# A graph-network stack on one core: when VectorE normalises and adds, and when ScalarE evicts, inside the slots of an interleaved schedule

## Chip, cores and metric

One NeuronCore of one Trainium2 chip. The metric is the device time of one execution in microseconds, as the median of several runs. All times below are microseconds (us) unless another unit stands beside them.

## The reference

Input: 128 graphs of 128 nodes, 128 features each, in float32, with a 128x128 adjacency matrix for each graph. Four layers follow each other, each added to its input and then layer-normalised over the features:

```python
x = _layernorm(x + _L0_gnn_ref(x, adj, W, bias, prelu_a))   # prelu(adj @ (x @ W) + bias)
x = _layernorm(x + _L1_gnn_ref(x, adj, weight, bias))       # adj @ (x @ weight) + bias
x = _layernorm(x + _L2_gnn_ref(x, adj, nodemask, ...))      # 5 rounds of message passing with a GRU cell
x = _layernorm(x + _L3_gnn_ref(x, adj, ...))                # 5 small graph convolutions on the first 25 nodes

def _L2_gnn_ref(...):
    A = (adj != 0).astype(x.dtype); h = x
    for l in range(5):
        m = einsum('bnd,de->bne', h, weight[l])
        agg = einsum('bij,bid->bjd', A, m)
        h = _gru_cell(agg, h, w_ih, w_hh, b_ih, b_hh)   # r, z: sigmoid; n: tanh; (1-z)*n + z*h
    return h * mask[..., None]
```

## The kernel before

The work is done in groups of 4 graphs (a 128x512 tile), 32 groups in all. Each engine has its own instruction stream, written out in Python, and the streams meet only at semaphores. Each engine executes its stream in order, so an instruction that waits holds up everything behind it on that engine.

There are three kinds of work. **A** is layers 0 and 1 with their two layer norms (steps k = 0 to 35, where step k works on several groups at once: on group k for the first product, on k-1 for the second, and so on, which the calls `has(1)` to `has(5)` ask for). **B** is the GRU layer: 160 items (32 groups times 5 message rounds), four groups ("streams") in turn, 20 items to a round over four groups. **C** is the last layer, in 8 steps.

The first 8 steps of A run alone (`ALONE`, `step_a`), and in them the weights of B are scaled, split in high and low halves, and multiplied (the functions `weights(k)` of each engine). From then on A is cut into five parts (`piece_a`, `PIECES` = 5) and one part goes into each **slot** of B (`slot_b(at, t)`, t = 0, 1, ...; `at(lag)` is the item that entered lag slots ago). So a **period** of five slots, t%5 = 0 to 4, carries one step of A, and four periods make one round of 20 slots, after which the pattern of extra work repeats. A ends at slot 139, the B items end at slot 161 or so, and C comes last. Below, "part 2 slot" is a slot with t%5 = 2, and "slot 7" of a round is t%20 = 7.

What one engine does in a slot, in the order of its stream:

- **TensorE**: the hidden-state products of gate R (L1509, L1510, L1514: three f16 matmuls of 512 columns), eight matmuls of 128 columns (L1541), the hidden products of Z and then of N, the part of A (`piece_a`), then the input products of R, I (for N) and Z. The Z product into its bank waits until the last Z was evicted (`b_z`), the N product waits until VectorE has read the last N (`b_t1`), and the last pass of R waits for the low half that VectorE wrote (`b_pl`, L1311).
- **ScalarE**: high half of the message (L872), tanh of the item before (L879, waits for L1299), high half of the next state (L890), the first sigmoid R (L904), then its part of A (`piece_a`: evictions L833, L837 and L839, L843, L846), the writes of x2 (`apply_x2`, L824), and last the sigmoid Z (L937).
- **VectorE**: L1273 (waits for the tanh), its part of A (`piece_a`), at t%5 = 2 a part of the preparation of C (`normalised`), then L1285 (here called **t1**; waits for the sigmoid R), L1292 (the new state), L1299, L1311, and in some slots L1319.
- **GpSimd**: low half of the state (L677, in slots whose item is not in message round 0), up to three 128x512 additions for items that leave B (L682, L688, L693, L701, L709), its part of A, and L723, which waits for the sigmoid Z.

GpSimd's part of A is: in part 1, the reciprocal standard deviation for layer 0 (`rstd`, L607 and L610, the latter a power on 128x4) from the mean and variance that VectorE wrote (`a_mv0`), signalled by `a_rs0`; in part 2, the sum of the relu output and x (L647), signalled by `a_xu`. VectorE's instructions L1233 need `a_rs0` and L1241 needs `a_xu`.

```python
                if part == 1 and has(2):                                             # GpSimd
                    rstd(MV0[p][:, :], VE0, RS0[p][:, :], G4, a_mv0, k - 1, a_ve0, a_rs0)
                if part == 2 and has(1):
                    pool.wait_ge(a_up, k)
                    pool.wait_ge(a_x1, k - 2)
                    nc.gpsimd.tensor_tensor(WS0[(m - 1) % 2][:, :], UP[:, :], X0[(m - 1) % 4][:, :], ALU.add)\
                      .then_inc(a_xu, 1)
```

## Time and profile before

| | |
|---|---|
| median of 3 runs | 1055.24 us (1049.76 to 1055.48) |
| the profiled execution's own time | 1055.48 us |
| its span, first to last instruction | 1053.4 us |
| TensorE busy | 965.4 us, 92% |
| VectorE busy | 885.1 us, 84% |
| ScalarE busy | 765.8 us, 73% |
| GpSimd busy | 756.0 us, 72% |
| granted TensorE clock, mean | 0.992 |

The profiled execution took 2.1 us more than its span. The first 55 us or so are A alone; the slots with both A and B reach to about 835 us; B alone goes on to about 940 us and C to the end. In the profile's rows, "idle before <- X" says what ended the idle time of an engine ahead of an instruction.

### The profile page before, as it was taken

What the parts mean: (1) busy time and instruction counts of PE and PEld (TensorE: products, weight loads), DVE (VectorE), ACT (ScalarE), POOL (GpSimd) and SP (SyncE); (2) the same over time, 40 slices, a digit from 0 to 9 for tenths busy, and PEclk for the clock granted to TensorE, in tenths of its full rate; (3) what the DMA queues carried; (4) which work ended last, traced back from release to release, by engine and by line L of the source; (5) the groups of instructions that cost most, each with busy time, mean ns of one, the idle gap of its engine ahead of it and who ended that gap; (6) DMA issues with size and microseconds to landing.
All of it is one profiled execution on the core that took longest, in us unless ns stands there. A gap on an engine that the chain in (4) does not pass through costs nothing.

```text
span 1053.4 us, 19369 instructions
## 1 busy us (share of the span) xinstructions
PE 965.4 (92%) x6010; PEld 581.9 (55%) x6010; DVE 885.1 (84%) x2190; ACT 765.8 (73%) x1319; POOL 756.0 (72%) x853
## 2 busy tenths in 40 slices
PE   6889999999999989999899999998899899989894
PEld 5755555555555555555455555555454444558783
DVE  5988889999888998899889998899888886964555
ACT  3778777777777777778777777778688787875552
POOL 3665657788787898789778888678788896975211
PEclk9999999999999999999999999999999999999997
DMA  5444336333544355433743366335533375441121
GB/s 162 113 89 91 71 76 116 81 72 69 118 106 90 61 101 102 91 70 72 127 97 81 61 116 122 73 70 102 112 71 56 69 144 80 75 80 38 32 57 31
DMA packets 295339, 90.72 MB, mean 86 GB/s; under 512 B 222448, under 2 KB 295109, under 8 KB 295237
## 3 DMA queue, kind: packets, MB, share of 16 engines
q1 hardware_dynamic: 295236, 89.49, 42.1%
q8 instruction: 48, 0.79, 0.3%
q14 instruction: 55, 0.44, 0.1%
HBM read 28.67 MB, written 8.81 MB: 36 GB/s over the span
## 4 chain that ended last, share of the span: by engine, by line
PE 50%; DVE 15%; ACT 14%; issue 12%; POOL 6%; DMA 1%; SPq 1%; POOLq 0%; DVEq 0%; ACTq 0%
PE psum L1509 11%; PE psum L1514 10%; PE psum L1510 10%; PE psum L1433 8%; ACT shared L937 4%; DVE n L1233 3%; PE psum L1541 2%; PE psum L1589 2%; PE psum L1622 2%; DVE shared L1285 2%; POOL shared L723 2%; ACT x L928 1%; DVE shared L1292 1%; DVE shared L1299 1%; PE psum L1608 1%
## 5 line engine op out<-in xcount | busy, mean ns | idle before, releaser
L723 POOL TENSOR_TENSOR shared<-shared 128x512 f32<-128x512 f32 x160 | 206.4, 1290 | 63.7 <-ACT shared L937 63.0
L1509 PE MATMUL psum<-shared,wh_hi 128*128 128x512 f16 x480 | 183.8, 383 | 47.3 <-ACT shared L937 36.1
L677 POOL TENSOR_TENSOR shared<-shared 128x512 f16<-128x512 f32 x128 | 150.8, 1178 | 87.3 <-ACT shared L890 86.5
L904 ACT ACTIVATE shared<-psum,brz,unscale 128x512 f32<-128x512 f32 x160 | 124.5, 778 | 90.5 <-PE psum L1514 88.4
L1514 PE MATMUL psum<-shared,wx_hi 128*128 128x512 f16 x480 | 182.1, 379 | 2.6 <-DVE shared L1311 2.5
L1510 PE MATMUL psum<-shared,wh_lo 128*128 128x512 f16 x480 | 182.3, 380 | 0.0
L1514 PE MATMUL psum<-shared,wh_hi 128*128 128x512 f16 x480 | 182.2, 380 | 0.0
L1509 PE MATMUL psum<-shared,wx_hi 128*128 128x512 f16 x480 | 181.9, 379 | 0.0
L1510 PE MATMUL psum<-shared,wx_lo 128*128 128x512 f16 x480 | 181.9, 379 | 0.0
L879 ACT ACTIVATE psum<-shared,nbn,nunscale 128x512 f32<-128x512 f32 x160 | 125.0, 781 | 61.4 <-DVE shared L1299 60.6
L1285 DVE SCALAR_TENSOR_TENSOR shared<-psum,bhn,shared 128x512 f32<-128x512 f32 x160 | 118.6, 741 | 38.9 <-ACT shared L904 37.8
L1311 DVE SCALAR_TENSOR_TENSOR shared<-psum,shared 128x512 f16<-128x512 f32 x160 | 109.3, 683 | 30.3 <-ACT shared L872 29.7
L937 ACT ACTIVATE shared<-psum,brz,unscale 128x512 f32<-128x512 f32 x160 | 124.1, 775 | 9.8 <-PE psum L1514 8.9
L1273 DVE SCALAR_TENSOR_TENSOR psum<-shared,psum 128x512 f32<-128x512 f32 x160 | 110.2, 689 | 13.7 <-ACT psum L879 11.7
L872 ACT ACTIVATE shared<-psum 128x512 f16<-128x512 f32 x160 | 95.3, 596 | 25.1 <-PE psum L1541 24.7
L1541 PEld LDWEIGHTS psum<-shared 128*128 128x128 f16 x1280 | 84.8, 98 | 43.8 <-DMA shared<-shared 6.9
L1299 DVE TENSOR_TENSOR shared<-psum,shared 128x512 f32<-128x512 f32 x160 | 108.7, 680 | 0.0
L1292 DVE SCALAR_TENSOR_TENSOR shared<-psum,shared 128x512 f32<-128x512 f32 x160 | 108.7, 679 | 0.1
L1509 PEld LDWEIGHTS psum<-shared,wh_hi 128*128 128x128 f16 x480 | 46.4, 97 | 111.4 <-ACT shared L937 52.9
L1541 PE MATMUL psum<-shared 128*128 128x128 f16 x1280 | 98.0, 220 | 4.9 <-DMA shared<-shared 4.7
L890 ACT ACTIVATE shared<-shared 128x512 f16<-128x512 f32 x128 | 79.9, 624 | 17.5 <-issue 13.5
L1514 PEld LDWEIGHTS psum<-shared,wx_hi 128*128 128x128 f16 x480 | 46.9, 98 | 65.8 <-DVE shared L1311 13.6
(187 smaller groups left out, 1830.6 us busy)
## 6 DMA issues: line engine op xcount, KB each, us to landing
m<-in_adj_dram SPq DMA_DIRECT2D x32, 256.0 KB, 3.2
m<-in_x_dram SPq DMA_DIRECT2D x32, 256.0 KB, 3.5
adjr<-in_adj_dram SPq DMA_DIRECT2D x32, 256.0 KB, 3.1
out_dram<-x SPq DMA_DIRECT2D x8, 768.0 KB
shared<-shared SPq DMA_TRANSPOSE x192, 3.1
out_dram<-shared SPq DMA_DIRECT2D x32, 50.0 KB
v<-in_L_gnn_W_dram SPq DMA_DIRECT2D x10, 128.0 KB, 2.4
x3q<-x SPq DMA_DIRECT2D x16, 50.0 KB
```

Source lines behind the costliest of these rows:

```text
L677: nc.gpsimd.tensor_tensor(HT_LO[s % 2], HT[s][:, :], HT_HI[s % 2], ALU.subtract).then_inc(b_htl, 1)
L723: nc.gpsimd.tensor_tensor(ZH[s % 2][:, :], ZW[s % 2][:, :], HT[s][:, :], ALU.mult).then_inc(b_zh, 1)
L879: nc.scalar.activation(C_B, RT[s % 2][:, :], ACT.Tanh, bias=nbn[:, 0:1], scale=nunscale[:, 0:1])\
L904: nc.scalar.activation(RT[s % 2][:, :], R_B, ACT.Sigmoid, bias=brz[:, 0:1], scale=unscale[:, 0:1]).then_inc(b_r, 1)
L937: nc.scalar.activation(ZW[s % 2][:, :], Z_B, ACT.Sigmoid, bias=brz[:, 1:2], scale=unscale[:, 1:2]).then_inc(b_z, 1)
L1285: nc.vector.scalar_tensor_tensor(RT[s % 2][:, :], N_B, bhn[:, 0:1], RT[s % 2][:, :], ALU.add, ALU.mult).then_inc(b_t1, 1)
L1292: nc.vector.scalar_tensor_tensor(HT[s][:, :], C_B, UP_H, ZH[s % 2][:, :], ALU.mult, ALU.add).then_inc(b_h, 1)
L1299: nc.vector.tensor_tensor(RT[s % 2][:, :], I_B, RT[s % 2][:, :], ALU.add).then_inc(b_t2, 1)
L1509: mm(dst, w_h[:, col:col + P], h[:, :], start=start, stop=False)
L1510: mm(dst, w_l[:, col:col + P], h[:, :], start=False, stop=False)
L1514: return mm(dst, w_h[:, col:col + P], lo[:, :], start=False, stop=stop)
L1541: last = mm(cols(P_B, i), cols(half, i), cols(A16[s], i), start=h == 0 and i == 0, stop=h == 1 and i == G4 - 1, skip_group_check=True)
```

## The change

The number of instructions of the parts of A stays as it was; their places in the streams change. On VectorE the normalisation of layer 0 (four `tensor_scalar`, before as two and two in parts 3 and 4, L1233) goes to part 2 as one block, through the helper `apply` (L994); the addition L1241 goes from part 4 to part 3; the statistics of layer 0 go from part 1 to part 0, and those of layer 1 from part 0 of the next step to part 4; `normalised` goes from t%5 = 2 to t%5 = 1. On ScalarE the part of A goes ahead of the sigmoid R. GpSimd's stream is the same, instruction for instruction. In the first 8 steps, the two loads of the small weights share one semaphore and TensorE waits for both in step 0, the transposes of mask and biases go from step 1 to step 0, `bias_parts(1)` and `fusion_top` change places, `gate_biases` goes from step 2 to step 6, the first two adjacency comparisons go from step 7 to step 6, and SyncE issues the loads for them and the 25x25 corner earlier.

```diff
-        w_ld_w0, w_ld_w1 = sem("w_ld_w0"), sem("w_ld_w1")
+        w_ld_misc = sem("w_ld_misc")
...
@@ SyncE
-            sp.dma_start(w0_sb[:, :], w0).then_inc(w_ld_w0, 16)
+            sp.dma_start(w0_sb[:, :], w0).then_inc(w_ld_misc, 16)
...
-            sp.dma_start(w1_sb[:, :], w1).then_inc(w_ld_w1, 16)
+            sp.dma_start(w1_sb[:, :], w1).then_inc(w_ld_misc, 16)
             sp.dma_start(fw[:, :], fusion_w.partition_broadcast(P)).then_inc(w_ld_fw, 16)
             load_a(3)
+            sp.dma_start(adj25[:, :].rearrange("s (i j) -> s i j", i=NODES),
+                         adj[:, 0:NODES, 0:NODES]).then_inc(w_ld_a25, 16)
...
-            for k in range(4, ALONE):
-                load_a(k)
             for s in range(2):
                 load_b(s, 0)
-            sp.dma_start(adj25[:, :].rearrange("s (i j) -> s i j", i=NODES),
-                         adj[:, 0:NODES, 0:NODES]).then_inc(w_ld_a25, 16)
-            for k in range(ALONE, ALONE + 2):
+            for k in range(4, ALONE + 2):
                 load_a(k)
@@ ScalarE, weights
-                if k == 1:
+                if k == 0:
                     act.wait_ge(w_tr, 1)
...
+                if k == 2:
                     act.wait_ge(w_v, W_FMX)
@@ ScalarE, slot_b
+                a = piece_of(t)
+                if a:
+                    piece_a(*a)
+                zeros(t)
                 x = at(2)
                 if x:
...
                     nc.scalar.activation(RT[s % 2][:, :], R_B, ACT.Sigmoid,
                                          bias=brz[:, 0:1], scale=unscale[:, 0:1]).then_inc(b_r, 1)
-                a = piece_of(t)
-                if a:
-                    piece_a(*a)
-                zeros(t)
@@ VectorE, weights
-            def first_adjacency():
...
                 if k == 0:
                     weights_top()
-                    fusion_top()
+                    bias_parts(1)
                 if k == 1:
                     weights_all()
-                    bias_parts(1)
+                    fusion_top()
                 if k == 2:
                     weights_scaled()
-                    gate_biases()
...
                 if k == 6:
                     message_weights((4,))
+                    gate_biases()
                     first_x()
-                if k == 7:
-                    first_adjacency()
@@ VectorE, piece_a
-                if part == 0 and has(4) and k > ALONE:
-                    p = m % 2
-                    norm(WS1[p], ST1, MV1[p], G4, a_w1, k - 3, a_bs1, a_mv1)
-                if part == 1 and has(2) and k > ALONE:
+                if part == 0 and has(2) and k > ALONE:
                     p = m % 2
                     norm(WS0[p], ST0, MV0[p], G4, a_w0, k - 1, a_bs0, a_mv0)
+                if part == 2 and has(2):
+                    p = m % 2
+                    apply(lambda i: cols(X1[(m - 2) % 4], i), WS0[p], MV0[p], RS0[p], G4, a_rs0, k - 1, a_x1)
                 if part == 3 and has(3):
...
-                if part >= 3 and has(2):
-                    p = m % 2
-                    dve.wait_ge(a_rs0, k - 1)
-                    for i in (0, 1) if part == 3 else (2, 3):
...
-                if part == 4 and has(1):
+                if part == 3 and has(1):
                     dve.wait_ge(a_un, k)
                     dve.wait_ge(a_xu, k)
...
+                if part == 4 and has(3):
+                    p = (m - 3) % 2
+                    norm(WS1[p], ST1, MV1[p], G4, a_w1, k - 2, a_bs1, a_mv1)
...
-                if t % PIECES == 2 and t >= L3_FROM:
+                if t % PIECES == 1 and t >= L3_FROM:
                     normalised(t // PIECES - L3_FROM // PIECES)
@@ TensorE, weights
                 if k == 0:
-                    pe.wait_ge(w_bias, 6)
-                    pe.wait_ge(w_ld_w0, 16)
-                if k == 1:
                     pe.wait_ge(w_ld_tr, 16 * 5)
...
+                    pe.wait_ge(w_bias, 6)
+                    pe.wait_ge(w_ld_misc, 16 * 2)
+                if k == 1:
                     pe.wait_ge(w_sc, W_TOP)
...
-                    pe.wait_ge(w_ld_w1, 16)
@@
-L3_FROM, L3_DEG, L3_AN, L3_POWS = 22, 6, 12, 14
+L3_FROM, L3_DEG, L3_AN, L3_POWS = 21, 6, 12, 14
```

VectorE's stream before, from L1273 of the part 2 slot of an early period to t1 of its part 3 slot (semaphores waited for in brackets; `n` holds X1 and WS1, `m` holds WS0):

```order
L1273 SCALAR_TENSOR_TENSOR psum<-shared,psum 128x512 [waits b_n,b_z]
L1285 SCALAR_TENSOR_TENSOR shared<-psum,bhn,shared 128x512 [waits b_hn,b_r]
L1292 SCALAR_TENSOR_TENSOR shared<-psum,shared 128x512 [waits b_q,b_zh]
L1299 TENSOR_TENSOR shared<-psum,shared 128x512 [waits b_I,b_t1]
L1311 SCALAR_TENSOR_TENSOR shared<-psum,shared 128x512 [waits b_ph]
L1273 SCALAR_TENSOR_TENSOR psum<-shared,psum 128x512 [waits b_n,b_z]
L1227 TENSOR_TENSOR n<-psum,n 128x512 [waits a_x2,a_z1]
L1233 TENSOR_SCALAR n<-m,x3q 128x128 [waits a_rs0]
L1233 TENSOR_SCALAR n<-m,x3q 128x128
L1285 SCALAR_TENSOR_TENSOR shared<-psum,bhn,shared 128x512 [waits b_hn,b_r]
```

There is nothing of A in the part 2 slot; in the part 3 slot stand the addition for layer 1 and half of the normalisation. The same stretch in the changed kernel:

```order
L1263 SCALAR_TENSOR_TENSOR psum<-shared,psum 128x512 [waits b_n,b_z]
L994 TENSOR_SCALAR n<-m,x3q 128x128 [waits a_rs0]
L994 TENSOR_SCALAR n<-m,x3q 128x128 x3
L1275 SCALAR_TENSOR_TENSOR shared<-psum,bhn,shared 128x512 [waits b_hn,b_r]
L1282 SCALAR_TENSOR_TENSOR shared<-psum,shared 128x512 [waits b_q,b_zh]
L1289 TENSOR_TENSOR shared<-psum,shared 128x512 [waits b_I,b_t1]
L1301 SCALAR_TENSOR_TENSOR shared<-psum,shared 128x512 [waits b_ph]
L1263 SCALAR_TENSOR_TENSOR psum<-shared,psum 128x512 [waits b_n,b_z]
L1223 TENSOR_TENSOR n<-psum,n 128x512 [waits a_x2,a_z1]
L1228 SCALAR_TENSOR_TENSOR m<-m,x3q 128x512 [waits a_xu,a_un]
L1275 SCALAR_TENSOR_TENSOR shared<-psum,bhn,shared 128x512 [waits b_hn,b_r]
```

The four `tensor_scalar` with their wait for `a_rs0` now stand ahead of t1 in the part 2 slot, and in the part 3 slot L1228 (L1241 of before) with its wait for `a_xu`.

ScalarE's stream before, from the tanh of a part 1 slot to its sigmoid Z:

```order
L879 ACTIVATE psum<-shared,nbn,nunscale 128x512 [waits b_h,b_t2]
L890 ACTIVATE shared<-shared 128x512 [waits b_tr0,b_hn,b_h]
L904 ACTIVATE shared<-psum,brz,unscale 128x512 [waits b_R]
L837 ACTIVATE m<-psum 128x512 [waits a_xu,a_z0]
L839 ACTIVATE m<-psum 128x512 [waits a_w0]
L937 ACTIVATE shared<-psum,brz,unscale 128x512 [waits b_Z]
```

and in the changed kernel:

```order
L879 ACTIVATE psum<-shared,nbn,nunscale 128x512 [waits b_h,b_t2]
L890 ACTIVATE shared<-shared 128x512 [waits b_tr0,b_hn,b_h]
L837 ACTIVATE m<-psum 128x512 [waits a_xu,a_z0]
L839 ACTIVATE m<-psum 128x512 [waits a_w0]
L908 ACTIVATE shared<-psum,brz,unscale 128x512 [waits b_R]
L937 ACTIVATE shared<-psum,brz,unscale 128x512 [waits b_Z]
```

The two evictions of part 1 now stand ahead of the sigmoid R (L904, now L908).

## Rows read from the trace of the kernel before

**Rows 1.** Windows, one round: us; PE, PEld, DVE, ACT, POOL busy (instructions); clock; DMA

```profile
399.44:514.18 114.74, 107.39 (x674) 61.82 (x673) 103.10 (x238) 87.28 (x149) 95.76 (x107) 1.00 0.45 91
```

**Rows 2.** Waits: engine, line, waited for, us in total, times, longest

```profile
ACT shared L904 <- PE psum L1514: 88.4, 93, 2.3
```

**Rows 3.** Timeline of the part 2 slots 2, 7, 12 and 17 of a round

```profile
396.79 0.75 DVE L1285 SCALAR_TENSOR_TENSOR shared<-psum,bhn,shared 128x512 f32<-128x512 f32 x1 [1.90 <-ACT shared L904]
397.14 1.02 POOL L610 TENSOR_TENSOR x3q<-x3q,half 128x4 f32<-128x4 f32 x1
399.64 0.38 PE L1509 MATMUL psum<-shared,wh_hi 128*128 128x512 f16 x1
...
426.11 0.75 DVE L1285 SCALAR_TENSOR_TENSOR shared<-psum,bhn,shared 128x512 f32<-128x512 f32 x1 [1.71 <-ACT shared L904]
428.44 0.38 PE L1509 MATMUL psum<-shared,wh_hi 128*128 128x512 f16 x1
429.13 1.27 POOL L723 TENSOR_TENSOR shared<-shared 128x512 f32<-128x512 f32 x1
...
454.07 0.75 DVE L1285 SCALAR_TENSOR_TENSOR shared<-psum,bhn,shared 128x512 f32<-128x512 f32 x1 [0.74 <-ACT shared L904]
455.95 1.27 POOL L723 TENSOR_TENSOR shared<-shared 128x512 f32<-128x512 f32 x1
456.39 0.38 PE L1509 MATMUL psum<-shared,wh_hi 128*128 128x512 f16 x1
...
484.10 0.38 PE L1509 MATMUL psum<-shared,wh_hi 128*128 128x512 f16 x1
485.30 1.27 POOL L723 TENSOR_TENSOR shared<-shared 128x512 f32<-128x512 f32 x1
```

**Rows 4.** Timeline of the part 3 slots that follow them

```profile
402.20 2.09 DVE L1233 TENSOR_SCALAR n<-m,x3q 128x128 f32<-128x128 f32 x2
402.93 1.28 POOL L647 TENSOR_TENSOR m<-m 128x512 f32<-128x512 f32 x1
405.69 0.38 PE L1509 MATMUL psum<-shared,wh_hi 128*128 128x512 f16 x1
...
431.47 1.27 POOL L647 TENSOR_TENSOR m<-m 128x512 f32<-128x512 f32 x1
433.97 0.38 PE L1509 MATMUL psum<-shared,wh_hi 128*128 128x512 f16 x1
...
461.38 1.27 POOL L647 TENSOR_TENSOR m<-m 128x512 f32<-128x512 f32 x1
461.93 0.38 PE L1509 MATMUL psum<-shared,wh_hi 128*128 128x512 f16 x1
...
490.40 0.38 PE L1509 MATMUL psum<-shared,wh_hi 128*128 128x512 f16 x1
```

**Rows 5.** Timeline of the part 4 slot 4, and of slot 5

```profile
409.82 1.15 POOL L709 TENSOR_TENSOR yb<-shared 128x512 f32<-128x512 f16 x1
409.87 1.65 DVE L1241 SCALAR_TENSOR_TENSOR m<-m,x3q 128x512 f32<-128x512 f32 x1
412.24 0.39 PE L1509 MATMUL psum<-shared,wh_hi 128*128 128x512 f16 x1 [1.04 <-DVE shared L1285]
414.30 0.70 DVE L1273 SCALAR_TENSOR_TENSOR psum<-shared,psum 128x512 f32<-128x512 f32 x1 [0.32 <-ACT psum L879]
...
419.00 0.69 DVE L1273 SCALAR_TENSOR_TENSOR psum<-shared,psum 128x512 f32<-128x512 f32 x1 [0.32 <-ACT psum L879]
```

**Rows 6.** Timeline, steps of A alone: four normalisations together

```profile
22.38 1.11 DVE L994 TENSOR_SCALAR n<-m,x3q 128x128 f32<-128x128 f32 x4 [0.93 <-POOL x3q L610]
```

**Rows 7.** The start: TensorE's second step; then line L438, the load of w1

```profile
9.45 0.58 PE L1431 MATMUL psum<-n 96*128 96x512 bf16 x1 [0.78 <-ACT m L775]
...
L438 SPq DMA_DIRECT2D w_sb<-in_L_gnn_weight_dram x1: 500/500/500, 9.7 to 9.7; - x1
...
DMA to landing us min/median/max: 4.2/4.2/4.2
```

More of the change, by code:

```diff
@@ L1228, in piece_a @@
                       .then_inc(a_w1, 1)
-                if part >= 3 and has(2):
-                    p = m % 2
-                    dve.wait_ge(a_rs0, k - 1)
-                    for i in (0, 1) if part == 3 else (2, 3):
-                        last = nc.vector.tensor_scalar(cols(X1[(m - 2) % 4], i), cols(WS0[p], i),
-                                                       MV0[p][:, 2 * i:2 * i + 1], RS0[p][:, i:i + 1],
-                                                       ALU.subtract, ALU.mult)
-                    if part == 4:
-                        last.then_inc(a_x1, 1)
-                if part == 4 and has(1):
+                if part == 3 and has(1):
                     dve.wait_ge(a_un, k)
```

## Prediction

> **What bounds the kernel now.** I read the windows first. In one round of 20 slots TensorE is busy for 107 of 114.7 us, VectorE for 103, GpSimd for 96 and ScalarE for 87 [rows 1]. So no engine has much room, and what decides is how they wait for each other inside a slot. A slot takes 5.7 us on average. The list of waits shows the largest one on ScalarE, 88 us in 93 waits ahead of the sigmoid R [rows 2]: idle time on an engine that has the time. TensorE's own waits stand in the timeline, and the reader should look at one point in each slot: the first of the N matmuls (a row PE L1509), since it may not start before t1 (DVE L1285) has read the last N. I call its start "N". In the four part 2 slots of a round N is at 399.64, 428.44, 456.39 and 484.10, in slots 2, 7, 12 and 17 [rows 3]. In the part 3 slots it is at 405.69, 433.97, 461.93 and 490.40 [rows 4], so that these slots take 6.05, 5.53, 5.54 and 6.30 us. In slots 2, 7 and 12 t1 ends early against N (397.54 against 399.64; 426.86 against 428.44; 454.82 against 456.39 [rows 3]): the part 2 slot has slack of 1.5 to 2 us on VectorE. In slot 4 it is the other way: TensorE waited 1.04 us for t1 [rows 5].
>
> **The change in part 2 slots: a new wait for GpSimd.** VectorE now has four `tensor_scalar` ahead of t1, and the first waits for `a_rs0`, the power L610 of GpSimd's part 1. GpSimd's stream is not changed, and it runs nearly a slot behind VectorE: L723 closes its slot and needs the sigmoid Z that closes ScalarE's. So its part 1 power ends when VectorE is already in the part 2 slot: at 398.16 in slot 2, after t1 of that slot had ended (397.54) [rows 3]. In slots 7, 12 and 17 L723 follows the power without a gap, so the start of L723 (429.13, 455.95, 485.30) marks the power's end to some 0.04 us; t1 had ended 2.3 us and 1.1 us before that in slots 7 and 12. Before the change this cost nothing, since the result was used in the next slot.
>
> The new t1 ends at: power's end + 0.1 for the signal + 1.11 for the four instructions [rows 6] + 0.75 for t1. N follows 0.05 later. If L723, ready at the same moment, gets in front of the first `tensor_scalar`, its 1.27 us comes on top, since such pairs do block each other: two L1233 took 2.09 us at 402.20, with L647 of GpSimd between 402.93 and 404.21 [rows 4], where four of the same kind take 1.11 us together [rows 6]; L1241 took 1.65 beside L709 [rows 5]. The stall of N against its place in the trace, without and with that block:
> - slot 2: 398.16 + 2.0 = 400.15, against 399.64: 0.5 us (L723 comes later there, no block).
> - slot 7: 429.17 + 2.0 = 431.15, against 428.44: 2.7, or 3.9.
> - slot 12: 455.99 + 2.0 = 458.0, against 456.39: 1.6, or 2.8.
> - slot 17: 485.34 + 2.0 = 487.35, against 484.10: 3.25, or 4.4.
>
> Together 8.1 to 11.6 us a round; I take the middle, 9.8, because the block needs GpSimd to be late, and a VectorE that waits lets it catch up.
>
> The Trainium skill ("SBUF — State Buffer", Who interferes with whom) says that VectorE and GpSimd share a port pair under an exclusive lock, and that whoever issues first keeps the other out for the whole instruction. The 2.09 and 1.65 us above agree. By that rule alone L723, which needs no signal, would go first each time, and the sum would be 11.6; if the lock were not held through an instruction it would be 8.1.
>
> **Part 3 slots: a second new wait.** L1241 moves ahead of t1 here and needs `a_xu`, GpSimd's L647 of part 2, which again runs in VectorE's part 3 slot: it ends at 404.21, 432.74 and 462.65 [rows 4]. GpSimd gets there only through a chain that begins with t1 of the part 2 slot (new state, tanh, high half, L677 or another addition, L647), and if t1 is late, so is L647. From the end of t1 to the end of L647 the trace has 6.7 us (slot 2 to 3), 5.9 (7 to 8) and 7.8 (12 to 13) [rows 3, 4]; for slot 17 to 18 I take the 5.9 of the nearest. After it come 0.05 + 0.66 (L1241 unblocked) + 0.74 for t1, 1.45 in all. So the slot takes 8.1, 7.35, 9.3 and 7.35 us instead of 6.05, 5.53, 5.54 and 6.30: +2.1, +1.8, +3.7, +1.05, together 8.6 a round. The low bound takes 0.75 off each, as ScalarE, once TensorE waits too, is less late within that chain (5.6). The high bound adds one block by an addition of 1.27 in two of the slots (11.2).
>
> **Part 4, 0 and 1 slots: what comes back.** Part 4 loses two L1233 and L1241 and gains the statistics of layer 1. A slot with the statistics takes VectorE 4.70 us (L1273 to L1273, 414.30 to 419.00) [rows 5]; slot 4 took 6.55 (N 405.69 to 412.24) [rows 4, 5]. It has L1319 too, 0.7 us, so it gains some 1.1; I take 1.1, 0.9, 0 and 0.8 for slots 4, 9, 14 and 19 (estimates: slots 14 and 19 also carry statistics of the GRU layer): 2.8 a round. Part 0 keeps its load; part 1 loses 1.26 us on VectorE, which TensorE's own work of the slot hides. `normalised` goes with the emptied slot: no cost.
>
> **ScalarE's order.** The eviction now fills the idle time ahead of the sigmoid R. Of 88 us of such idle time [rows 2] only what delays the sigmoid Z, and by it TensorE, counts. Where there is no idle time, the sigmoid R comes 0.6 us later. I take a gain of 2.1 us a round, with bounds of 0 and 3.
>
> **Start.** TensorE's second step began at 9.45. It now waits for w1 too, issued at 9.7 and landed 4.2 us later [rows 7]: 13.9, so 4.45 us late. About 1.2 us of this is given back by `gate_biases` leaving step 2, and taken again in step 6; the last steps alone are bound by VectorE, and a wait for the adjacency loads at the first slots goes. I take 3 us (1 to 5).
>
> **The sum.** A round: 9.8 + 8.6 - 2.8 - 2.1 = 13.5 us (bounds: 8.1 + 5.6 - 3 - 3 = 7.7 and 11.6 + 11.2 - 2.8 = 20). The normalisation moves for k up to 33, that is 22 periods from slot 22 on, 5.5 rounds: 74 us (42 to 110). The three periods of round 0 that have it carry no additions of the GRU layer: 3 us in all (1 to 7). With the start that is 80 us (44 to 122). The profiled execution took 1055.5, which is the median too within 0.3: 1135.5, say 1135 us. C is not touched.
>
> **Rivals.**
> 1. *Only the first wait costs.* VectorE is held at `a_rs0`, but by then GpSimd's L647 is no later than the old schedule allowed, and the part 3 slots stay nearly as they were. For it: L1233 in slot 3 already ended with L647. Against it: L647 hangs on t1 by the chain above. A round then costs 8.1 + 2 - 2.8 - 3 = 4.3, times 5.5 is 24; with the start and round 0, 1085 us (bounds 1070 to 1098).
> 2. *Every block goes against VectorE.* The four instructions stand back to back, and each meets an addition of GpSimd. For it: the pair of 2.09. Against it: after L723 GpSimd waits for VectorE and leaves the port free. 20 us a round: 1175.
> 3. *Faster.* If GpSimd's power were over before VectorE comes to it, VectorE would lose its blocked pairs (2.8 a round) and ScalarE its idle time (2.1), 27 us over the run, less the start: 1031. It decides at the point where the power ends before L1273 of the part 2 slot; in the trace it ends after t1 or near it in every class, hence a small chance.
> 4. *No difference.* The gain of part 4 and of ScalarE's order balances the stall of part 2, which shrinks as VectorE enters the part 2 slot earlier after its empty part 1. But the stall is set by GpSimd, which enters no earlier. 1055.
>
> **Chances.** My forecast 0.57, rival 1 0.18, rival 2 0.14, rival 3 0.05, rival 4 0.06. The range reaches from rival 1's time, 1082, to just short of rival 2's, 1172. A difference of about 1% is what a measurement of this kernel can tell from none. Faster by over 1%: 0.05; within 1%: 0.06; slower: 0.89.
>
> **What would show it.** In the changed kernel's waits, VectorE's L994 should wait for L610, some 2 to 4 us in each part 2 slot from slot 22 on, and L1228 (L1241 before) for L647, in part 3 slots; together over 80 us. TensorE's N should wait for t1 in these slots, and its busy share fall to some 85%. Part 4 slots should take near 5 us. GpSimd's and VectorE's busy times should change little. If VectorE shows no wait for GpSimd in part 2 slots, the prediction is wrong; if the waits are there and N does not wait, TensorE had slack that I did not see.

## The result, and the profile after

The changed kernel takes 1166.55 us (median of 4 runs, 1163.73 to 1168.01), the kernel before 1055.36 beside it (1049.76 to 1056.25): ratio 1.1063 [1.1019, 1.1106], 111 us slower. Forecast were 1135 us and 1082 to 1172. The profiled execution took 1165.9 us, its span is 1164.0. The time is inside the range and 32 us over the point: the added time is 111 where 80 was forecast. What part 4 was to give back did not come, and the first slots cost more than forecast.

The same 20 slots as in [rows 1], slots 62 to 81, in windows:

```profile
455.51:587.79 132.28, 113.45 (x672) 63.81 (x672) 99.17 (x238) 89.34 (x148) 94.61 (x106) 0.96 0.39 79
```

The round grew from 114.74 to 132.28 us. VectorE, ScalarE and GpSimd are busy for about as long as before (99, 89, 95 against 103, 87, 96). Nobody has more to do: the 17.5 us are waiting. TensorE's 6 us more of busy time are a lower clock (0.96 for 1.00); an experiment below asks what those cost. The page says the same of the whole run, and its chain that ended last now runs through GpSimd:

```profile
PE 1013.0 (87%) x6010; PEld 599.4 (51%) x6010; DVE 864.1 (74%) x2190; ACT 777.3 (67%) x1319; POOL 748.0 (64%) x853
...
PE 30%; POOL 29%; issue 20%; ACT 9%; DVE 9%; SPq 2%; DMA 1%; POOLq 0%; DVEq 0%; ACTq 0%
```

Where the one large wait was ScalarE's 88 us [rows 2], the waits of the changed kernel are these (engine, line, waited for, us, times, longest):

```profile
POOL shared L676 <- ACT shared L890: 160.4, 85, 4.2
ACT psum L879 <- DVE shared L1289: 151.3, 61, 5.2
...
PE psum L1498 <- DVE shared L1275: 87.8, 38, 4.1
DVE n L994 <- POOL x3q L609: 85.5, 27, 4.6
...
DVE m L1228 <- POOL m L646: 49.9, 24, 4.0
...
ACT shared L908 <- PE psum L1503: 33.6, 23, 3.3
```

Read it from L994 on. VectorE waits 27 times for GpSimd's power (L609) and 24 times for its addition (L646), 135 us in all. TensorE's N waits 88 us for t1 (L1275), ScalarE's tanh 151 for VectorE, and GpSimd itself 160 for the ScalarE instruction behind that tanh. It is a ring: whoever is late makes itself late in the next slot. The waits of such a ring can't be added up to a loss; what a slot costs is read from the distance from N to N (as in the prediction, N is the start of the first N matmul of a slot, here L1498, and t1 is now L1275).

The part 2 slot that the prediction worked out at +3.9 with the block (slot 67, the one of 428.44 in [rows 3]):

```profile
484.81 1.02 POOL L609 TENSOR_TENSOR x3q<-x3q,half 128x4 f32<-128x4 f32 x1
485.80 1.26 POOL L722 TENSOR_TENSOR shared<-shared 128x512 f32<-128x512 f32 x1
485.86 2.05 DVE L994 TENSOR_SCALAR n<-m,x3q 128x128 f32<-128x128 f32 x4 [4.63 <-POOL x3q L609]
487.83 0.74 DVE L1275 SCALAR_TENSOR_TENSOR shared<-psum,bhn,shared 128x512 f32<-128x512 f32 x1
...
488.63 0.39 PE L1498 MATMUL psum<-shared,wh_hi 128*128 128x512 f16 x1 [3.27 <-DVE shared L1275]
```

L722 starts 0.06 us ahead of L994, which then takes 2.05 us instead of 1.11 [rows 6]; t1 follows, and TensorE stands for 3.27 us. The part 3 slots behind it and behind slot 72:

```profile
492.33 1.27 POOL L646 TENSOR_TENSOR m<-m 128x512 f32<-128x512 f32 x1
...
493.56 1.27 POOL L722 TENSOR_TENSOR shared<-shared 128x512 f32<-128x512 f32 x1
...
493.71 1.65 DVE L1228 SCALAR_TENSOR_TENSOR m<-m,x3q 128x512 f32<-128x512 f32 x1 [1.74 <-POOL m L646]
...
496.09 0.39 PE L1498 MATMUL psum<-shared,wh_hi 128*128 128x512 f16 x1 [1.75 <-DVE shared L1275]
...
528.28 1.65 DVE L1228 SCALAR_TENSOR_TENSOR m<-m,x3q 128x512 f32<-128x512 f32 x1 [3.04 <-POOL m L646]
```

Here is the second wait, also with a block (1.65 us for an instruction that takes 0.75 in slots 63 and 78). Both waits were forecast, the block in part 3 only in the high bound. What was not forecast at all stands on ScalarE, in the part 4 slot that follows (slot 69):

```profile
497.26 0.78 ACT L879 ACTIVATE psum<-shared,nbn,nunscale 128x512 f32<-128x512 f32 x1 [3.03 <-DVE shared L1289]
...
497.98 0.61 ACT L890 ACTIVATE shared<-shared 128x512 f16<-128x512 f32 x1
...
498.50 0.57 ACT L843 ACTIVATE n<-psum 128x512 f32<-128x512 f32 x1
...
498.98 0.76 ACT L908 ACTIVATE shared<-psum,brz,unscale 128x512 f32<-128x512 f32 x1
...
499.64 0.87 ACT L824 ACTIVATE x<-n,x3q 128x128 f32<-128x128 f32 x2
499.89 0.38 PE L1498 MATMUL psum<-shared,wh_hi 128*128 128x512 f16 x1 [0.32 <-ACT shared L908]
...
500.41 0.62 ACT L917 ACTIVATE shared<-x 128x512 f16<-128x512 f32 x1
500.93 0.77 ACT L937 ACTIVATE shared<-psum,brz,unscale 128x512 f32<-128x512 f32 x1
...
501.75 0.39 PE L1498 MATMUL psum<-shared,wh_hi 128*128 128x512 f16 x1 [0.61 <-ACT shared L937]
```

ScalarE stood for 3.03 us ahead of the tanh (L879), which begins 1.17 us after the N of slot 68 (496.09); in the kernel before it began 0.75 us after it. Six more instructions stand in ScalarE's queue between it and the sigmoid Z (L937), one behind the other almost without a gap. TensorE then waits for ScalarE twice, 0.32 and 0.61 us. VectorE is lighter in this slot, and that gives nothing back.

From the starts of N over five rounds (slots 24 to 123), in us a slot of each part, and the pieces of the run around them:

| | part 2 | part 3 | part 4 | part 0 | part 1 | a round | N of slot 3 | slots 4 to 23 |
|---|---|---|---|---|---|---|---|---|
| before | 5.88 | 5.86 | 6.13 | 5.48 | 5.39 | 114.9 | 65.6 | 110.2 |
| after | 8.41 | 8.21 | 6.13 | 5.24 | 5.24 | 133.0 | 74.7 | 122.9 |

The five rounds add 90 us, slots 4 to 23 add 12.8 and the way to slot 3 adds 9.1, in sum 112; the spans differ by 1164.0 - 1053.4 = 110.6, so that the slots behind 123 and C add nothing on balance.

### The profile page after: what moved, and what is told of

The parts are those of the page before. It is cut to its first block, busy times and chain, and to the rows that moved or that the text cites. A ratio compares the mean times of both kernels' runs of the same rounds, so it can differ in the third digit from the quotient of the medians.

```text
span 1164.0 us, 19370 instructions
## 1 busy us (share of the span) xinstructions
PE 1013.0 (87%) x6010; PEld 599.4 (51%) x6010; DVE 864.1 (74%) x2190; ACT 777.3 (67%) x1319; POOL 748.0 (64%) x853
## 4 chain that ended last, share of the span: by engine, by line
PE 30%; POOL 29%; issue 20%; ACT 9%; DVE 9%; SPq 2%; DMA 1%; POOLq 0%; DVEq 0%; ACTq 0%
POOL shared L722 7%; PE psum L1498 6%; PE psum L1503 6%; PE psum L1499 6%; POOL shared L676 4%; PE psum L1422 4%; POOL x3q L609 4%; POOL yb L708 2%; POOL shared L700 2%; PE psum L1578 2%; ACT shared L937 2%; POOL m L646 2%; PE psum L1530 2%; POOL yb L692 1%; DVE shared L1275 1%
## 5 line engine op out<-in xcount | busy, mean ns | idle before, releaser
L1498 PE MATMUL psum<-shared,wh_hi 128*128 128x512 f16 x480 | 185.8, 387 | 107.0 <-DVE shared L1275 87.8
L676 POOL TENSOR_TENSOR shared<-shared 128x512 f16<-128x512 f32 x128 | 150.8, 1178 | 160.9 <-ACT shared L890 160.4
L722 POOL TENSOR_TENSOR shared<-shared 128x512 f32<-128x512 f32 x160 | 203.4, 1271 | 72.9 <-ACT shared L937 72.3
L879 ACT ACTIVATE psum<-shared,nbn,nunscale 128x512 f32<-128x512 f32 x160 | 124.7, 779 | 151.4 <-DVE shared L1289 151.3
L1503 PE MATMUL psum<-shared,wx_hi 128*128 128x512 f16 x480 | 189.3, 394 | 4.7 <-DVE shared L1301 3.6
L1498 PE MATMUL psum<-shared,wx_hi 128*128 128x512 f16 x480 | 190.8, 397 | 0.0
L1499 PE MATMUL psum<-shared,wx_lo 128*128 128x512 f16 x480 | 190.0, 396 | 0.0
L1503 PE MATMUL psum<-shared,wh_hi 128*128 128x512 f16 x480 | 185.4, 386 | 0.0
L1499 PE MATMUL psum<-shared,wh_lo 128*128 128x512 f16 x480 | 184.9, 385 | 0.0
L1275 DVE SCALAR_TENSOR_TENSOR shared<-psum,bhn,shared 128x512 f32<-128x512 f32 x160 | 118.6, 741 | 42.7 <-ACT shared L908 41.5
L908 ACT ACTIVATE shared<-psum,brz,unscale 128x512 f32<-128x512 f32 x160 | 124.2, 776 | 37.2 <-PE psum L1503 33.6
L937 ACT ACTIVATE shared<-psum,brz,unscale 128x512 f32<-128x512 f32 x160 | 123.5, 772 | 32.0 <-PE psum L1503 32.0
L1498 PEld LDWEIGHTS psum<-shared,wh_hi 128*128 128x128 f16 x480 | 46.8, 97 | 186.1 <-DVE shared L1275 108.8
L1301 DVE SCALAR_TENSOR_TENSOR shared<-psum,shared 128x512 f16<-128x512 f32 x160 | 109.5, 684 | 25.9 <-ACT shared L872 24.9
L994 DVE TENSOR_SCALAR n<-m,x3q 128x128 f32<-128x128 f32 x128 | 61.3, 539 | 85.6 <-POOL x3q L609 85.5
L1263 DVE SCALAR_TENSOR_TENSOR psum<-shared,psum 128x512 f32<-128x512 f32 x160 | 110.2, 689 | 13.3 <-ACT psum L879 11.2
L890 ACT ACTIVATE shared<-shared 128x512 f16<-128x512 f32 x128 | 79.9, 624 | 11.3 <-issue 6.6
```

The source lines that it names most:

```text
L676: nc.gpsimd.tensor_tensor(HT_LO[s % 2], HT[s][:, :], HT_HI[s % 2], ALU.subtract).then_inc(b_htl, 1)
L722: nc.gpsimd.tensor_tensor(ZH[s % 2][:, :], ZW[s % 2][:, :], HT[s][:, :], ALU.mult).then_inc(b_zh, 1)
L879: nc.scalar.activation(C_B, RT[s % 2][:, :], ACT.Tanh, bias=nbn[:, 0:1], scale=nunscale[:, 0:1])\
L908: nc.scalar.activation(RT[s % 2][:, :], R_B, ACT.Sigmoid, bias=brz[:, 0:1], scale=unscale[:, 0:1]).then_inc(b_r, 1)
L937: nc.scalar.activation(ZW[s % 2][:, :], Z_B, ACT.Sigmoid, bias=brz[:, 1:2], scale=unscale[:, 1:2]).then_inc(b_z, 1)
L1263: nc.vector.scalar_tensor_tensor(C_B, ZW[s % 2][:, :], 1.0, C_B, ALU.subtract, ALU.mult)\
```

## The experiments

Two theories of the main term. W: VectorE waits for GpSimd's late results and TensorE for VectorE. O: the new order on ScalarE puts the eviction (and its wait for TensorE) ahead of the sigmoid R, and the sigmoid Z comes late. Beside them the start, and later the clock (a lower granted clock costs the time by itself) and Q (ScalarE's queue behind a late tanh bounds part 4).

**VectorE as before.** The changed kernel with VectorE's part of A put back (`normalised` too):

```diff
+                if part == 0 and has(4) and k > ALONE:
+                    norm(WS1[p], ST1, MV1[p], G4, a_w1, k - 3, a_bs1, a_mv1)
+                if part == 1 and has(2) and k > ALONE:
                     norm(WS0[p], ST0, MV0[p], G4, a_w0, k - 1, a_bs0, a_mv0)
-                if part == 2 and has(2):
-                    apply(...)
+                if part >= 3 and has(2):
+                    for i in (0, 1) if part == 3 else (2, 3):
...
-                if part == 3 and has(1):
+                if part == 4 and has(1):
```

> The changed kernel with VectorE's parts of A (and the place of normalised) as before; ScalarE's order and the first eight steps stay changed. Theory W (VectorE waits for GpSimd's power and addition, and TensorE for VectorE): the whole of the slots' 100 us goes, and what is left is the start: 1055 + 4 to 8 = 1059 to 1063 us. Theory O (the eviction ahead of the sigmoid R is what holds the slots up): 1100 us or more stays.

1045.81 us, 0.9936 [0.9913, 0.996] to before: 121 us of the changed kernel go with these lines, and what is left of the change is a small gain. (The time is 13 us under the one expected, which left out what ScalarE's order gains.) W holds, O does not.

**ScalarE's order back.** The changed kernel with the eviction behind the sigmoid R again:

```diff
-                a = piece_of(t)
-                if a:
-                    piece_a(*a)
-                zeros(t)
...
+                a = piece_of(t)
+                if a:
+                    piece_a(*a)
+                zeros(t)
```

> The changed kernel with ScalarE's eviction behind the sigmoid R again. Theory W: 1155 to 1175 us, since only TensorE's 0.3 us waits for the sigmoid R ahead of the R products go, and some idle time comes back. Theory O: under 1130 us.

1171.82 us, 1.1132 [1.1101, 1.1163]: 5 us slower than the changed kernel. The order is a gain, not the fault; 133.0 us a round become 134.0.

**The start back.** The changed kernel with the loads, waits and order of the first eight steps as before; its core:

```diff
+            for k in range(4, ALONE):
+                load_a(k)
...
-                if k == 0:
+                if k == 1:
...
-                    bias_parts(1)
+                    fusion_top()
...
+                    gate_biases()
...
+                if k == 7:
+                    first_adjacency()
...
-                    pe.wait_ge(w_ld_misc, 16 * 2)
+                    pe.wait_ge(w_ld_w0, 16)
...
+                    pe.wait_ge(w_ld_w1, 16)
```

> The changed kernel with the first eight steps as before. In the traces the first L1263 is 9.4 us later than L1273 was; of this VectorE's wait for GpSimd in slot 2 is 3 us, which stays. Theory W with a start that is carried to the end: 1160 to 1162 us. Rival: the slots behind it swallow the start, 1166.

1162.23 us, 1.1039 [1.1004, 1.1075], 4 us less than the changed kernel. N of slot 3 comes at 69.4 instead of 74.7, still 3.8 later than before: the new start is 5.4 of the 9.1 us. The rest is a wait that the prediction left out, since the four instructions stand already in part 2 of slot 2. In the changed kernel:

```profile
66.22 2.90 DVE L994 TENSOR_SCALAR n<-m,x3q 128x128 f32<-128x128 f32 x4 [3.15 <-POOL x3q L609]
69.05 0.68 DVE L1301 SCALAR_TENSOR_TENSOR shared<-psum,shared 128x512 f16<-128x512 f32 x1
...
69.78 0.39 PE L1503 MATMUL psum<-shared,wx_hi 128*128 128x512 f16 x1 [2.19 <-DVE shared L1301]
```

Here it is not t1 but the low half (L1301) behind the four that TensorE waits for, 2.19 us.

**GpSimd earlier.** If the moved instructions only came too soon for GpSimd's results, then moving GpSimd's two pieces one part up as well must take the waits away:

```diff
+                if part == 0 and has(2):
+                    rstd(MV0[p][:, :], VE0, RS0[p][:, :], G4, a_mv0, k - 1, a_ve0, a_rs0)
...
-                if part == 1 and has(2):
-                    rstd(MV0[p][:, :], VE0, RS0[p][:, :], G4, a_mv0, k - 1, a_ve0, a_rs0)
-                if part == 2 and has(1):
+                if part == 1 and has(1):
```

> The changed kernel, in which GpSimd does the power of layer 0 in part 0 instead of 1 and the addition L646 in part 1 instead of 2, so that both results are there a slot before VectorE asks. Theory W: the waits for GpSimd in parts 2 and 3 go, and with them most of 100 us: 1060 to 1085 us. Theory O: it stays above 1130. If VectorE's four normalisations in one slot are themselves too long (1.1 us plus blocks by GpSimd): 1085 to 1110.

1046.37 us, 0.9938 [0.9913, 0.9962]. VectorE's waits for L609 shrink from 85.5 us to 0.9, those for L646 go, and a round is 113.5 us; the time is even under the 1060 that theory W named as its lowest. So the whole main term is the order of VectorE's pieces against GpSimd's. The part 2 slot still takes 6.55 us, for a reason that is worth a look:

```profile
453.08 1.27 POOL L722 TENSOR_TENSOR shared<-shared 128x512 f32<-128x512 f32 x1
453.23 4.53 DVE L994 TENSOR_SCALAR n<-m,x3q 128x128 f32<-128x128 f32 x4
454.30 1.16 POOL L676 TENSOR_TENSOR shared<-shared 128x512 f16<-128x512 f32 x1
455.41 1.04 POOL L692 TENSOR_TENSOR yb<-yb,maskT 128x512 f32<-128x512 f32 x1
456.41 1.26 POOL L646 TENSOR_TENSOR m<-m 128x512 f32<-128x512 f32 x1
457.63 1.27 POOL L722 TENSOR_TENSOR shared<-shared 128x512 f32<-128x512 f32 x1
...
458.48 0.39 PE L1498 MATMUL psum<-shared,wh_hi 128*128 128x512 f16 x1 [1.47 <-DVE shared L1275]
```

GpSimd has five instructions in a row here, and the four `tensor_scalar` take 4.53 us instead of 1.11. That is the mechanism of rival 2, found where GpSimd has a row of work ready. In the changed kernel it has not: behind L722 it waits for ScalarE (L890, 160 us in the list above), which waits for VectorE.

**Only the normalisations.** The kernel before with nothing but the four `tensor_scalar` moved to part 2:

```diff
+                if part == 2 and has(2):
+                    apply(...)
-                if part >= 3 and has(2):
-                    for i in (0, 1) if part == 3 else (2, 3):
...
```

> The kernel before, with one part of the change alone: VectorE's four normalisations of layer 0 in part 2, behind their wait for GpSimd's power. Theory W, the first wait alone: a stall of about 10 us a round in the part 2 slots, some 2 to 4 us a round back in parts 3 and 4, 3 us in slot 2: 1085 to 1105 us. If the order of the statistics or the place of L1241 were what matters: 1055.

1117.66 us, 1.0606 [1.0562, 1.065], 64 us slower than the kernel before and 13 over the range expected; part 2 takes 8.33 us. The first wait alone is there at its full size (83 us on VectorE), and part 3, in which nothing new waits, grows from 5.86 to 6.67 in its wake. Part 4 gives back 0.5 us a slot.

**One of GpSimd's pieces earlier.** The changed kernel with only the power in part 0:

```diff
+                if part == 0 and has(2):
+                    rstd(MV0[p][:, :], VE0, RS0[p][:, :], G4, a_mv0, k - 1, a_ve0, a_rs0)
...
-                if part == 1 and has(2):
-                    rstd(MV0[p][:, :], VE0, RS0[p][:, :], G4, a_mv0, k - 1, a_ve0, a_rs0)
```

> The changed kernel, GpSimd's power of layer 0 in part 0, its addition L646 still in part 2. Takes away the first wait alone. Theory W: the 10 us a round of part 2 go and round 0's too, the second wait stays as a chain of its own: 1085 to 1110 us. If L646 was late only because VectorE was held in part 2, the second wait costs nothing once the first is gone: 1050 to 1065.

1110.78 us, 1.0543 [1.0497, 1.0589], 56 us less. Part 2 is at 6.15, part 3 at 8.24, in the mean as in the changed kernel (8.21). First slots 67 and 68, then slot 73:

```profile
453.03 1.11 DVE L994 TENSOR_SCALAR n<-m,x3q 128x128 f32<-128x128 f32 x4
...
460.04 1.27 POOL L646 TENSOR_TENSOR m<-m 128x512 f32<-128x512 f32 x1
...
461.42 0.75 DVE L1228 SCALAR_TENSOR_TENSOR m<-m,x3q 128x512 f32<-128x512 f32 x1 [1.68 <-POOL m L646]
...
492.81 1.26 POOL L646 TENSOR_TENSOR m<-m 128x512 f32<-128x512 f32 x1
...
494.18 1.65 DVE L1228 SCALAR_TENSOR_TENSOR m<-m,x3q 128x512 f32<-128x512 f32 x1 [3.96 <-POOL m L646]
...
496.55 0.61 PE L1498 MATMUL psum<-shared,wh_hi 128*128 128x512 f16 x1 [3.97 <-DVE shared L1275]
```

Without the first wait VectorE still waits 63 us for L646, so that the second wait was not made by the first. But the equal mean hides different slots. Slot 73 takes 9.67 us in both kernels; slot 68 takes 5.80 instead of 7.46, near the 5.53 of before; over five rounds slot 8 of a round takes 6.38 instead of 7.32, and slots 3 and 18 take 8.37 and 8.58 instead of 7.86 and 8.01. In the first round (slots 8, 13 and 18) part 3 takes 5.69 instead of 7.46: there the second wait went with the first.

And only the addition in part 1:

```diff
-                if part == 2 and has(1):
+                if part == 1 and has(1):
```

> The changed kernel, GpSimd's addition L646 in part 1 ahead of nothing it was behind before, its power still in part 1. Takes away the second wait alone, but puts the addition into the slot of the power. Theory W: the 8 us a round of part 3 go, the stall of part 2 stays, and may grow where the addition stands ahead of L722: 1120 to 1140 us. If the two waits are one chain and removing either is enough: under 1090.

1146.71 us, 1.0889 [1.0834, 1.0944], 20 us less. The second wait is gone and part 3 falls to 7.10, but part 2 rises to 9.41, since the addition now stands in GpSimd's queue in the slot in which VectorE waits for the power. Part 4, behind a part 3 slot without a wait of its own, takes 5.25 us instead of 6.13. Alone the two moves bring 56 and 20 us, together 120. What either wait costs depends on the other.

**VectorE's addition back in part 4.** On VectorE, ahead of the statistics of layer 1:

```diff
-                if part == 3 and has(1):
+                if part == 4 and has(1):
```

> The changed kernel with L1241's addition in part 4 again, ahead of the statistics of layer 1. Takes away VectorE's second wait without moving anything on GpSimd. Theory W: part 3 gives back up to 8 us a round, part 4 takes 0.7 us per slot: 1125 to 1140 us. If the second wait is only the first one passed on: 1160 or more.

1126.27 us, 1.0702 [1.065, 1.0754], 40 us less. Part 3 takes 7.39, part 4 5.29. With no wait of its own part 3 keeps 1.5 of its 2.35 us over before: as in the two other runs in which part 2 stalls and part 3 has no wait for GpSimd (6.67 and 7.10), the stall of part 2 reaches into it. So part 3 was slow for two reasons, and each alone makes up a good part of it.

**ScalarE's order alone.** The kernel before with only the eviction moved ahead of the sigmoid R:

```diff
+                a = piece_of(t)
+                if a:
+                    piece_a(*a)
+                zeros(t)
...
-                a = piece_of(t)
-                if a:
-                    piece_a(*a)
-                zeros(t)
```

> The kernel before with ScalarE's order of the change alone. The changed kernel with VectorE put back measured 1045.8 with the changed start in it. Theory: the order gives some 10 us and the start costs some 4, so this gives 1038 to 1044 us. Rival: the start is free in that kernel, and this is 1046 too.

1036.82 us, 0.9844 [0.9803, 0.9884]: the fastest kernel of all, 16.5 us under the one before. The wait of [rows 2] now reads

```profile
ACT shared L908 <- PE psum L1514: 27.3, 30, 1.2
```

Of 88 us of idle time 61 went, and a round fell by 2.2 us (112.75 for 114.92). This and the first experiment differ in the start alone: 1036.82 against 1045.81, so that the new start goes with 9 us here. Of these, 4.8 stand at N of slot 3 (64.5 and 69.3), near the 5.4 of the changed kernel. The rest comes later, a little in the rounds (113.1 us for 112.8) and more behind slot 123; why is not shown.

**Work for TensorE while it waits.** In the changed kernel TensorE repeats gate Z's first three products three times in each part 2 slot:

```diff
+                    a = piece_of(t)
+                    for again in range(3 if a and a[0] == 2 and a[3](2) else 0):
+                        hi_passes(Z_B, wh_hi, wh_lo, P, HT_HI[p], True)
+                        lo_pass(Z_B, wh_hi, P, HT_LO[p], True)
```

> The changed kernel; in part 2 slots TensorE does the first three products of gate Z three times more, ahead of the real ones and into the same bank (1.95 us of work at full clock, where its stalls at N are 2.0 to 3.3 us long). In the changed kernel 139 of the 512-column matmuls ran at the lower clock, 0.22 us longer each, 30 us in all, in stretches behind the stalls. Theory C (the lower clock costs time of its own): the granted clock rises from 0.951 to over 0.98 and the time falls by 10 to 25 us, 1142 to 1157. Rival (the slow matmuls fall where TensorE waits anyway): 1166, or a few us more where a stall is shorter than the filler.

1164.4 us, 1.1054 [1.1011, 1.1096], beside 1.1063 [1.1019, 1.1106] of the changed kernel: the same. The granted clock rose from 0.951 to 0.976 and the slow matmuls (over 0.42 us for 128x512) fell from 139 to 81. So four in ten of the slow matmuls went and no time with them. The filler takes some time itself, and the pieces differ (slots 4 to 23 took 121.1 us for 122.9, part 4 6.53 for 6.13), so that this could hide a small cost of the clock, but not a large one.

**ScalarE's four L824 together.** Q's test: the two of ScalarE's part 3, which stand in the queue above, go to its part 2:

```diff
-                if a and a[0] in (2, 3) and a[3](4):
-                    apply_x2(a[1] - 4, (0, 1) if a[0] == 2 else (2, 3))
+                if a and a[0] == 2 and a[3](4):
+                    apply_x2(a[1] - 4, range(G4))
```

> The changed kernel with ScalarE's four L824 all in part 2, none in part 3. The part 4 slots did not become shorter as forecast: N to N 5.7 to 6.6 us where 4.9 to 5.8 was worked out. Theory Q (in the slot behind the late tanh, ScalarE's queue of tanh, state, eviction, sigmoid R, L824 and sigmoid Z is what TensorE's Z products wait for): 0.87 us less in 22 part 4 slots, less what part 2 loses: 1145 to 1160. Rival (the lower clock of TensorE alone fills these slots): 1166.

1155.71 us, 1.0972 [1.0932, 1.1011], 11 us less. Part 4 falls from 6.13 to 5.63, while part 3 grows by 0.25. Q holds for 0.5 us of a slot.

**GpSimd earlier, and the start back.** The two diffs of "GpSimd earlier" and "The start back" together, on the changed kernel.

> The changed kernel with GpSimd's power and addition one part earlier and the first eight steps as before. The former alone measured 1046.4, the start alone brought 4 to 9 us: 1037 to 1042 us. If what is left of the start is swallowed: 1046.

1045.55 us, 0.9931 [0.9906, 0.9956], against 1046.37: the same. N of slot 3 comes 1.0 us sooner (69.8 for 70.8), where "ScalarE's order alone" and "VectorE as before" lay 4.8 apart (64.5 and 69.3). The start's cost depends on what else is late on VectorE there; which instruction takes it up I did not find out.

## Why the prediction was right, and where it was wrong

- **The first new wait: right in mechanism, and in size in part by luck.** Forecast were stalls of 0.5, 3.9, 2.8 and 4.4 us with the block, in sum 11.6, without it 8.1, and 9.8 was taken. In that round the four slots took 7.81, 9.02, 8.13 and 8.88 us against 6.27, 5.75, 5.74 and 5.76: +10.3. All four blocks of L994 took 2.05 to 2.17 us, also in slot 2, where none was forecast. The Trainium skill's rule of the shared port ("SBUF — State Buffer", Who interferes with whom), by which the first to issue keeps the other out, agrees: L722 needs no signal and was first (485.80 against 485.86). The reason given for the middle value, that a waiting VectorE lets GpSimd catch up, did not hold. The blocks came each time; each cost 0.9 to 1.1 us instead of the 1.27 that was added for one.
- **The second new wait: right in size (+8.0 in that round, 8.6 forecast), with two errors that cancel and a reason that was half right.** From the end of t1 to the end of L646 it took 5.03 us in slots 67 to 68 (488.57 to 493.60), where 5.9 was taken, and 7.24 in slots 72 to 73, where 7.8 was; but L1228 then met a block (1.65 us instead of the 0.66 of the sum), which the forecast had only in its high bound. The prediction also hung the wait on a late t1 of part 2. In the run with the early power the part 2 slots 2 and 17 of a round are as short as before (5.63 and 5.68 us for 6.26 and 5.76), and slots 3 and 18 behind them still stall; in slot 12 blocks still make t1 late (7.29 for 5.74). In slot 8 half of the stall went with the first wait, in the first round nearly all of it. So rival 1's conclusion was wrong too: in three of the four part 3 slots of a round the second wait needs no first.
- **What part 4 gives back: wrong, the step that failed.** Forecast was a gain of 2.8 us a round, on the ground that the slot goes by VectorE's load. In that round it lost 0.8 (25.1 us for 24.3 in four slots), over five rounds it gained nothing. After a stalled part 3 slot the tanh comes late, and ScalarE's queue behind it, not VectorE's, sets N. The step looked at one engine's load in a slot whose schedule the change had just moved. Putting ScalarE's work elsewhere gave 0.5 us a slot. Where part 3 has no wait for GpSimd, part 4 does become shorter: 5.25 us with GpSimd's addition early and 5.29 with VectorE's addition back, for 6.13. In both of these the tanh of slot 69 begins 0.04 us after N of slot 68, instead of 1.17. The second run has more work on VectorE in this slot and is as fast, so that it is the late tanh and not VectorE's load that takes the gain away.
- **ScalarE's order: right as a term, and half of it lost here.** 2.1 us a round were forecast; on the kernel before it is 2.2, in the changed kernel 1.1. That a ScalarE which waits for late slots has less to win would explain it; no run shows it by itself.
- **The sum a round.** 13.5 forecast, 18.0 measured over five rounds: part 2 +10.1, part 3 +9.4, part 4 0.0, the other two -1.6. Of the 4.5 missing, 2.8 is the part 4 step. Counted as the forecast was, over slots 22 to 131, the loss is 97 us where 74 was forecast; the slots behind 131 and C then gave some 5 back.
- **Round 0: mis-sized.** 3 us forecast, 9.6 measured in slots 4 to 21 (the 12.8 of slots 4 to 23 hold the first two slots of the forecast's rounds, 3.2 us). I took it that GpSimd is in time where the GRU layer's additions are missing. It is not: part 2 costs 1.1 us a slot there, part 3 1.9 and part 4 0.5, and with the addition back in part 4 slots 4 to 23 take 115.6 instead of 122.9.
- **The start: mis-sized.** 3 us forecast, 9.1 measured, of which 5.4 is the start itself and 3.8 the wait in slot 2, which has the four instructions too and was overlooked. TensorE's second step began at 13.51 (13.9 forecast), just behind the landing of w1. But TensorE had already stood for 3.18 us, up to 11.95, for the loads behind the transposes that the change puts into the same step, a wait that the prediction does not name. What was taken as given back later was not.
- **The rivals.** Rival 2's 1175 is nearer than the forecast's 1135, but not by its mechanism: it had each of four instructions blocked, and here one block was added. Rival 3 has the right condition (GpSimd's results early enough) and, once the condition was made true, 1046 us instead of its 1031. Rivals 1 and 4 did not occur.
- **Slips in the working.** The sum's own bounds, 44 to 122 us, give 1100 to 1178, and not the stated range of 1082 to 1172. Its low end is called rival 1's time, which was worked out as 1085. Rival 2's 20 us a round come to 1172 with the start and round 0, not 1175. The 0.1 us for the signal measured 0.03 to 0.04. The measured 1166.55 lies inside either range.
- **What should show it.** L994's wait for L609 and L1228's for L646 (135 us, "over 80"), TensorE's wait for t1, a busy share of 87% ("some 85%") all came. Part 4 "near 5 us" did not.

## What to carry to other kernels

Before an instruction is moved earlier in one engine's order, look up where in the trace its operand is ready, not where in the program it is computed: a result that GpSimd makes "a part earlier" was ready nearly a slot late, and 120 us lay in that. If the consumer is to move up, its producer must move with it, and both moves must be tried together, since here they brought 56 and 20 us alone and 120 together. And a slot that follows a stalled one is not bounded by the engine that bounded it before: count the queue of every engine behind the instruction that comes late. Of a change with several parts time each one by itself; this one held the best edit of all, 16.5 us in four moved lines.

## What the chip showed that was not expected

**The instruction that needs no signal mostly gets in first.** L994 waits for a signal of GpSimd's power, and L722 follows the power on GpSimd itself. In slots 67, 72 and 77 L722 began 0.06 to 0.07 us ahead of L994, in slot 62 it began 0.06 us after the first of the four, and each time the four took 0.9 to 1.1 us longer. Beside a GpSimd with five instructions in a row, the four took 4.53 us instead of 1.11.

**A lower clock behind stalls, at no cost that was found.** TensorE stood for 2.32 us in slot 73; the windows around it (the last columns are the granted clock, DMA share, GB/s):

```profile
525.00:530.60 5.60, 3.33 (x21) 1.52 (x19) 2.56 (x4) 2.81 (x5) 4.38 (x4) 1.00 0.25 47
530.60:534.80 4.20, 4.15 (x14) 2.12 (x15) 4.10 (x14) 2.94 (x6) 1.56 (x2) 0.59 0.02 4
```

Behind the stall the granted clock fell (0.59 over this stretch), from 2.4 to 1.2 GHz for most of it, and matmuls took 0.64 instead of 0.38 us. Over the run this is 139 matmuls, but the run with the filler had 81 and the same time. That a TensorE which waits for VectorE again in the next slot loses nothing by being slow would explain it; it was not shown by itself.
